# LayerNorm application and the end of quantisation moved from VectorE to GpSimd and ScalarE in a post-norm decoder layer

### What does this kernel compute?

```python
x = layernorm(x + attention(x))          # 16 heads of 16, softmax
x = layernorm(x + expert(x, side, ctx))  # per batch, below
x = layernorm(x + ffn(x))                # silu(x W1') * (x W3'), Hadamard over 1024, W2'

def smooth_quant_linear(x, w):
    s = sqrt(max(amax_x, EPS) / max(amax_w, EPS))   # per channel
    xs, ws = x / s, w * s
    x_scale, w_scale = rowmax|xs| / 127, rowmax|ws| / 127
    x_q = clip(round(xs / x_scale), -127, 127)
    w_q = clip(round(ws / w_scale), -127, 127)
    return x_q @ w_q.T * x_scale * w_scale.T

def expert(x, guw, dw):                  # both weights are inputs, one of each per batch
    gate, up = split(smooth_quant_linear(x, guw))
    return smooth_quant_linear(silu(gate) * up, dw)
```

### Which lines change?

GpSimd applies LayerNorm 2, and LayerNorm 3 of batches 0 to 2, right behind its power; VectorE did so before. The int16 clip on VectorE is gone: GpSimd subtracts the rounding constant from the activation half and ScalarE from the weight half, both writing bfloat16. The rounding of layer 2's activations moves from VectorE to GpSimd too. TensorE waits for both halves. The tables that set the order of work on every engine are new throughout; of them only rows for the steps around the change and for attention are shown, the removed ones first.

```diff
-            "stat1": (23, 64, 97, 134),
-            "pow1": (5, 16, 24, 36),
-            "apply1": (27, 66, 99, 136),
-            "round1": (35, 58, 80, 103),
-            "xround1": (12, 19, 28, 39),
-            "clip1": (39, 77, 112, 144),
-            "qturn1": (54, 85, 119, 151),
-            "round2": (51, 71, 95, 112),
-            "xround2": (61, 94, 126, 155),
-            "clip2": (62, 96, 128, 156),
-            "pre": (65, 101, 132, 158),
-            "stat2": (67, 103, 133, 159),
-            "pow2": (17, 27, 35, 45),
-            "apply2": (69, 106, 135, 160),
-            "turn2": (76, 111, 143, 167),
-            "x2_lo": (72, 109, 138, 162),
-            "residual": ((111,), (140,), (161,)),
-            "pow3": ((29,), (38,), (46,)),
-            "rows": ((116,), (143,), (163,)),
-            "burst": (0, 2, 5, 8, 10, 14, 16, 18, 20, 26, 29, 30, 32, 35, 37, 39, 40, 43, 45, 48, 52, 59, 63, 67, 73, 79, 82, 86, 89, 100, 103, 113, 114, 122, 125, 129, 134),
-            "max": (0, 2, 4, 5, 6, 8, 9, 10, 11, 14, 16, 17, 19, 22, 24, 26, 28, 31, 34, 38, 40, 51, 55, 63, 71, 76, 78, 80, 83, 98, 107, 113),
-            "exp": (8, 10, 12, 16, 18, 20, 21, 22, 25, 26, 27, 28, 30, 31, 33, 38, 44, 47, 50, 54, 57, 60, 64, 68, 74, 76, 79, 82, 87, 91, 93, 97),
-            "pv": (24, 27, 31, 34, 38, 44, 47, 57, 68, 81, 90, 95, 107, 117, 132, 136),
-            "merge": (13, 15, 18, 21, 25, 33, 37, 46, 60, 79, 84, 91, 105, 114, 127, 130),
...
+            "stat1": (24, 58, 92, 123),
+            "pow1": (11, 17, 28, 39),
+            "apply1": (26, 60, 93, 125),
+            "round1": (38, 56, 81, 105),
+            "xround1": (14, 20, 31, 42),
+            "qturn1": (54, 80, 116, 152),
+            "round2": (49, 71, 95, 113),
+            "xround2": (16, 24, 36, 47),
+            "pre": (63, 90, 119, 141),
+            "stat2": (65, 91, 120, 142),
+            "pow2": (19, 27, 38, 49),
+            "turn2": (77, 104, 142, 167),
+            "x2_lo": (69, 94, 122, 144),
+            "residual": ((96,), (124,), (143,)),
+            "pow3": ((30,), (40,), (50,)),
+            "burst": (0, 2, 6, 8, 10, 21, 22, 23, 25, 27, 29, 30, 32, 34, 36, 38, 41, 48, 55, 58, 62, 65, 67, 69, 74, 83, 86, 89, 94, 111, 115, 118, 124, 127, 130, 132, 136),
+            "max": (0, 3, 4, 5, 6, 8, 9, 10, 12, 14, 16, 17, 19, 21, 23, 25, 31, 40, 43, 47, 53, 57, 59, 61, 71, 73, 76, 80, 86, 101, 102, 103),
+            "exp": (15, 16, 17, 20, 21, 22, 23, 25, 26, 28, 29, 33, 37, 43, 46, 47, 48, 50, 53, 54, 61, 64, 67, 70, 78, 83, 87, 89, 92, 94, 97, 100),
+            "pv": (24, 28, 31, 35, 39, 50, 59, 64, 72, 76, 91, 97, 119, 128, 134, 139),
+            "merge": (11, 15, 18, 22, 27, 38, 48, 55, 66, 70, 82, 88, 104, 117, 118, 121),
...
@@ -372,6 +370,23 @@
                 pool.wait_ge(done, value)
                 nc.gpsimd.tensor_tensor(dst, src, exponent, ALU.pow).then_inc(made, 1)
 
+            def round_rows(b, width, rounded, made):
+
+                e = b % 2
+                for i in range(TT):
+                    last = nc.gpsimd.tensor_scalar(scaled[e][:, i, 0:width], scaled[e][:, i, 0:width],
+                                                   qinv[e][:, i:i + 1], ROUND, ALU.mult, ALU.add)
+                last.then_inc(rounded, 1)
+                pool.wait_ge(rounded, b + 1)
+                nc.gpsimd.tensor_scalar(quant[e][:, 0:TT, 0:width], scaled[e][:, 0:TT, 0:width], ROUND, None,
+                                        ALU.subtract).then_inc(made, 1)
+
+            def apply_norm(src, mv, rs, dst, done):
+                for k in range(TT):
+                    last = nc.gpsimd.tensor_scalar(dst[:, k, :], src[:, k, :], mv[:, k, 0:1], rs[:, k:k + 1],
+                                                   ALU.subtract, ALU.mult)
+                last.then_inc(done, 1)
+
             def split_w1(j):
                 pool.wait_ge(w1_hi_made, j + 1)
                 nc.gpsimd.tensor_tensor(w1_lo[:, j, :], w1_raw[:, j % 2, :], w1_hi[:, j, :].bitcast(f32),
@@ -405,14 +420,19 @@
                     power(ratio1, b + 1, ratio[b % 2][:], smooth[b % 2][:, 1, :], half[:], root1)
                 for b in due("xround1", t):
                     pool.wait_ge(inv1, b + 1)
-                    for i in range(TT):
-                        last = nc.gpsimd.tensor_scalar(scaled[b % 2][:, i, :], scaled[b % 2][:, i, :],
-                                                       qinv[b % 2][:, i:i + 1], ROUND, ALU.mult, ALU.add)
-                    last.then_inc(xround1, 1)
+                    round_rows(b, D, xround1, xquant1)
                 for b in due("root2", t):
                     power(ratio2, b + 1, ratio[b % 2][:, 0:1], smooth[b % 2][:, 1, 0:1], half[:, 0:1], root2)
+                for b in due("xround2", t):
+                    pool.wait_ge(inv2, b + 1)
+                    round_rows(b, I, xround2, xquant2)
                 for b in due("pow2", t):
-                    power(var2, b + 1, vareps[b % 2][:], rstd[b % 2][:], minus_half[:], rstd2)
+                    e = b % 2
+                    power(var2, b + 1, vareps[e][:], rstd[e][:], minus_half[:], rstd2)
+                    pool.wait_ge(rstd2, b + 1)
+                    if b >= 2:
+                        pool.wait_ge(ffn_read, b - 1)
+                    apply_norm(mid[e], meanvar[e], rstd[e], x2[e], x2_done)
                 for i in turns("w2_sum", t):
                     sum_w2(i)
                 for j in turns("w2_split", t):
@@ -428,6 +448,10 @@
                                             hidden[:, p % 2, :], hi, ALU.subtract).then_inc(hidden_lo, 1)
                 for b, _p in pieces("pow3", t):
                     power(var3, b + 1, vareps3[:], rstd3[:], minus_half[:], rstd3_made)
+                    pool.wait_ge(rstd3_made, b + 1)
+                    if b:
+                        pool.wait_ge(out_written, 16 * b)
+                    apply_norm(pre3, meanvar3, rstd3, y_sb, y_done)
 
             for t in range(LAST):
                 tick(t)
@@ -489,12 +513,17 @@
             x_high(2)
             read_unit(4)
 
-            def quantise(b, inv, width, made):
+            def quantise(b, inv, width, rounded, made):
+
+                e = b % 2
                 act.wait_ge(inv, b + 1)
                 for i in range(TT, 2 * TT):
-                    last = nc.scalar.activation(scaled[b % 2][:, i, 0:width], scaled[b % 2][:, i, 0:width], ACT.Copy,
-                                                bias=ROUND, scale=qinv[b % 2][:, i:i + 1])
-                last.then_inc(made, 1)
+                    last = nc.scalar.activation(scaled[e][:, i, 0:width], scaled[e][:, i, 0:width], ACT.Copy,
+                                                bias=ROUND, scale=qinv[e][:, i:i + 1])
+                last.then_inc(rounded, 1)
+                act.wait_ge(rounded, b + 1)
+                nc.scalar.activation(quant[e][:, TT:2 * TT, 0:width], scaled[e][:, TT:2 * TT, 0:width], ACT.Copy,
+                                     bias=-ROUND).then_inc(made, 1)
 
             def copy_scales(b, wrow, made):
                 act.wait_ge(wrow, b + 1)
@@ -511,7 +540,7 @@
                 for n in turns("exp", t):
                     exponentials(n)
                 for b in due("round1", t):
-                    quantise(b, inv1, D, round1)
+                    quantise(b, inv1, D, round1, wquant1)
                 for b in due("wcopy1", t):
                     copy_scales(b, wrow1, wcopied1)
                 for b in due("qcopy1", t):
@@ -525,7 +554,7 @@
                     act.wait_ge(gate_copied, NP * (b + 1))
                     nc.scalar.activation(gate[:], gate[:], ACT.Silu).then_inc(gate_silu, 1)
                 for b in due("round2", t):
-                    quantise(b, inv2, I, round2)
+                    quantise(b, inv2, I, round2, wquant2)
                 for b in due("wcopy2", t):
                     copy_scales(b, wrow2, wcopied2)
                 for b in due("qcopy2", t):
...
@@ -700,13 +729,6 @@
                 dve.wait_ge(scale_made, b + 1)
                 nc.vector.reciprocal(qinv[e][:], qscale[e][:]).then_inc(inv_made_, 1)
 
-            def clip(b, done, width, made):
-
-                e = b % 2
-                dve.wait_ge(done, b + 1)
-                low = scaled[e][:].bitcast(i16).rearrange("p t (n two) -> p t n two", two=2)[:, :, 0:width, 0]
-                nc.vector.tensor_scalar(quant[e][:, :, 0:width], low, QMAX, -QMAX, ALU.min, ALU.max).then_inc(made, 1)
-
             def dequantise(e, part):
                 for k in range(TT):
                     last = nc.vector.scalar_tensor_tensor(
@@ -787,9 +809,6 @@
                     scale_both(b, bcast1, x1[b % 2], side_sb[b % 2], D, scaled1)
                 for b in due("qscale1", t):
                     quant_scales(b, scaled1, D, scale1, inv1)
-                for b in due("clip1", t):
-                    dve.wait_ge(xround1, b + 1)
-                    clip(b, round1, D, clip1)
```

(132 more changed lines are left out.)

### What does the profiler show before the change?

One profiled execution on the slowest core, in us unless ns is written; L12 is line 12 of the kernel. 1 busy time (PEld: TensorE's weight loads), 2 busy tenths in 40 slices (PEclk: granted clock), 3 DMA queues, 4 the chain that ended last, 5 costly groups with the idle time before them and its releaser, 6 DMA issues.

```text
span 254.2 us, 4622 instructions
## 1 busy us (share of the span) xinstructions
PE 212.7 (84%) x1860; PEld 172.9 (68%) x1860; DVE 170.9 (67%) x369; ACT 109.5 (43%) x163; POOL 66.3 (26%) x61
## 2 busy tenths in 40 slices
PE   0899999973966579794999999899889878887993
PEld 0888888752634354562977778777759777787992
DVE  4338335368468996899967899964479774775344
ACT  4353355545126347542268452347850234311320
POOL 3030000007974953103000434110233220631001
PEclk9999999999599955899799999999999999999999
DMA  6990000045002020020000010001000010001001
GB/s 206 360 311 3 0 3 0 3 139 203 3 1 85 0 83 3 0 62 3 0 4 0 3 62 3 0 0 44 0 4 0 0 43 3 1 3 41 0 3 41
DMA packets 9718, 10.91 MB, mean 43 GB/s; under 512 B 481, under 2 KB 8929, under 8 KB 9697
## 3 DMA queue, kind: packets, MB, share of 16 engines
q1 hardware_dynamic: 9152, 10.09, 12.2%
q10 hardware_dynamic: 544, 0.52, 0.6%
HBM read 9.57 MB, written 1.05 MB: 42 GB/s over the span
## 4 chain that ended last, share of the span: by engine, by line
PE 65%; DVE 21%; ACT 7%; issue 4%; DMA 2%; POOL 1%; POOLq 0%; DVEq 0%
PE ffn_ps L919 15%; PE score_ps L971 11%; PE mlp_ps L919 10%; PE pv_ps L996 6%; PE ffn_ps L1037 5%; DVE rowmax L721 4%; PE mlp_ps L1021 3%; PE mlp_ps L1065 2%; PE turned_ps L919 2%; PE mlp_ps L1016 2%; PE turned_ps L976 2%; DVE o_pair L756 2%; PE score_ps L1037 2%; DMA wqkv_raw<-in_w_qkv 2%; DVE hidden L862 2%
## 5 line engine op out<-in xcount | busy, mean ns | idle before, releaser
L721 DVE TENSOR_REDUCE rowmax<-score_ps 128x4 f32<-128x1024 f32 x32 | 39.0, 1218 | 22.4 <-PE score_ps L971 22.4
L507 ACT ACTIVATE probs<-turned_ps 128x1024 f32<-128x1024 f32 x32 | 32.8, 1025 | 39.0 <-PE turned_ps L976 38.3
L971 PE MATMUL score_ps<-k_rows,q_rows 32*128 32x256 f32 x256 | 38.7, 421 | 10.3 <-DVE rowmax L721 5.1
L976 PE MATMUL turned_ps<-q_rows,k_rows 32*128 32x256 f32 x256 | 38.7, 422 | 1.3 <-ACT probs L507 1.3
L971 PEld LDWEIGHTS score_ps<-k_rows,q_rows 32*128 32x128 f32 x256 | 24.1, 196 | 18.9 <-issue 16.0
L919 PE MATMUL ffn_ps<-x2t_hi,w_hi 128*128 128x256 f32 x100 | 30.7, 307 | 4.0 <-ACT gate L560 2.2
L919 PE MATMUL ffn_ps<-x2t_lo,w_hi 128*128 128x256 f32 x100 | 28.3, 283 | 0.0
L919 PE MATMUL ffn_ps<-x2t_hi,w_lo 128*128 128x256 f32 x100 | 28.2, 282 | 0.0
L919 PEld LDWEIGHTS ffn_ps<-x2t_hi,w_hi 128*128 128x128 f32 x100 | 19.0, 190 | 8.9 <-ACT gate L560 4.4
L976 PEld LDWEIGHTS turned_ps<-q_rows,k_rows 32*128 32x128 f32 x256 | 23.4, 196 | 2.3 <-issue 1.6
L996 PE MATMUL pv_ps<-probs,v_ext 128*32 128x256 f32 x256 | 18.9, 416 | 5.2 <-DVE q_rows L742 3.5
(11 more groups left out here) (181 smaller groups left out, 548.1 us busy)
## 6 DMA issues: line engine op xcount, KB each, us to landing
w_raw<-in_w_gate_up SPq DMA_DIRECT2D x4, 512.0 KB, 4.6
side_t<-in_side_cols SPq DMA_DIRECT2D x1, 1024.0 KB, 8.7
x_tok<-in_x_rows SPq DMA_DIRECT2D x1, 1024.0 KB, 11.4
side_sb<-in_side_rows SPq DMA_DIRECT2D x4, 256.0 KB, 4.7
w_raw<-in_w_down SPq DMA_DIRECT2D x1, 1024.0 KB, 5.2
out_dram<-y_sb SPq DMA_DIRECT2D x3, 256.0 KB, 2.4
wqkv_raw<-in_w_qkv ACTq DMA_DIRECT2D x2, 256.0 KB, 4.6
xt_raw<-in_x_cols SPq DMA_DIRECT2D x2, 256.0 KB, 4.7
```

The source lines that it names most:

```text
L507: nc.scalar.activation(probs[:, n % RING], turned_ps[:].rearrange("p (i n) -> p i n", i=2), ACT.Exp, scale=SCALE).then_inc(exp_done, 1)
L721: nc.vector.tensor_reduce(out=rowmax[:, b % 2, h:h + 2, :], in_=score_ps[:].rearrange("p (h t n) -> p h t n", h=2, t=TT), axis=AX.X, op=AL ...
L971: last_score = nc.tensor.matmul(score_ps[:, o:o + S], q_rows[rows, b, h // HG, toks], k_rows[rows, b, h // HG, :], start=True, stop=True)
L976: last_turned = nc.tensor.matmul(turned_ps[:, o:o + S], k_rows[rows, b, h // HG, toks], q_rows[rows, b, h // HG, :], start=True, stop=True)
```

### How long did it take before?

| What | Value |
|---|---|
| Time, median of 3 runs | 255.39 us (254.35 to 255.91) |
| The profiled execution's own time; its span | 256.29 us; 254.2 us |
| Busy in the span: PE | 212.7 us (84%) |
| DVE | 170.9 us (67%) |
| ACT | 109.5 us (43%) |
| POOL | 66.3 us (26%) |
| Chain that ended last, by engine | PE 65%, DVE 21%, ACT 7%, issue 4%, DMA 2%, POOL 1% |
| DVE clip pass of layer 2, L708, 128x512, 4 times | 1.7 us busy, mean 422 ns |
| DVE LayerNorm 3 of batches 0 to 2, L662 to y_sb, 128x256, 6 times | 2.4 us busy, mean 436 ns |
| DVE merge pass, L756, 128x128, 16 times | 9.8 us busy, mean 610 ns |
| PE's waits for DVE: x1 or x2 to be turned (L1016) | 3.9 us in 4, the longest 2.0 us |
| PE's waits for DVE: row maxima (L971) | 5.1 us in 6, the longest 1.4 us |

### Did it help?

New time over old: 1.048, so slower.

| | Time, us | Ratio to before |
|---|---|---|
| Before | 254.87 (254.30 to 255.91) | |
| After | 267.14 (265.86 to 270.35) | 1.048, 95% interval 1.0397 to 1.0564 |

A forecast was written before the change was run, and what follows sets the result against it. VectorE was taken to pace the attention between 53 and 130 us; 3 us back there and 0.5 to 1 later, taken as 3.4, gave 255.4 - 3.4 = 252.0 us, range 247.5 to 256.0.

The forecast's parts named there:

- GpSimd at about 0.5 us for 128x256: Moved passes on GpSimd: each taken to cost about 0.5 us for 128x256, from a row of the profile before.
- The latency of a chain hardly moves: Serial chain: two GpSimd passes of 0.5 us replace two of 0.41 and a hand-over; layer 1's quantisation about 0.3 us longer.
- VectorE loses 11.7 us: VectorE sheds LayerNorm 2 (2.9), wide clips (2.8), layer-2 rounding (1.9), narrow clips (1.7), LayerNorm 3 (2.4): 11.7 us.
- 3 us come back in the first stage, 0.5 to 1 later: Of 4.7 us taken off VectorE in the first stage (53 to 130 us), 3 return; 0.5 to 1 in later ones.
- The remade tables fill the gaps: First stage, 53 to 130 us: the new order fills the gaps, so 3 of 4.7 us come back.
- The rival of contention: Three VectorE passes beside new GpSimd work lose 1.7 us each, 257.1 us; no own chance, slower by over 1% 0.15.

### Why was the prediction wrong?

Predicted were 252.0 us, with a range of 247.5 to 256.0; measured were 267.1 us, 12.3 us slower than before instead of 3.4 faster.

**The main cause** is two things together that make each other dearer: the moved GpSimd passes run long, in the serial chain of every batch, and the new order of work. The kernel before took 255.6 us. With the work moved it took 257.5 us with short passes in the old order, 260.0 with short passes in the new order, 260.7 with long passes in the old order, and 267.1 with long passes in the new one, which is the changed kernel. (Short is the same work in other operations, with a small negation on VectorE.) So of the 12.3 us the short form alone gives back 7.1, the old order alone 6.5, and both together 9.6. Counted from the other end, the long form costs 3.2 us by itself and the new order 2.5; the 3.9 us beyond their sum appear only where both are present (an estimate from the intervals of the four ratios puts the uncertainty of this part at some 2.6 us either way). No share of these 3.9 us belongs to one of the two alone.

What moving the work costs even with short passes and the old order is 257.5 against 255.6 us, 1.9 us, and its cause stays open. With the 9.6 us that makes 11.5; the 0.8 us left of the 12.3 are within the spread of the kernel before from call to call (254.9 to 255.7 us). In that kernel one slot, moved by a step, had been worth 4.9 us, so the 1.9 us may be another slot; and its chain holds two VectorE passes over 128x32 that took 3.72 us together beside GpSimd's old passes over 128x1024 (all 16 of them 7.3 us against 3.9 before, while the 16 merge passes fell from 9.8 to 7.9).

```profile
72.90 3.72 DVE shift L762 x2
```

Which part of the new order costs was not settled either; putting batch 3's projection and LayerNorm 1 ahead gave nothing (269.3 us). A candidate that no run tested stands in the traces: every kernel with the new order has 12 loads of function tables on ScalarE, every one with the old order 8, at 1.28 us each. Between 135 and 188 us the chain of the changed kernel passes all eight loads of that stretch, the chain of the kernel before two.

**"GpSimd at about 0.5 us for 128x256."** This step, the price of a moved pass, failed. The 0.50 us row was a multiplication and an addition; the change subtracts. Subtract-then-multiply took 1.22 us. The subtraction over 128x512, which the prediction estimated at 1.0 us from that row, took 1.50 us, and over 128x256 0.86 us. The moved LayerNorm and subtraction passes add up to 26.4 us on GpSimd (9.7 + 7.3 + 6.0 + 3.4), and to 11.7 us in the short form. The Trainium skill's GPSIMD Engine Reference, section Engine selection, calls one-input elementwise work on GpSimd "roughly line-rate". This case's traces come near that for add-then-multiply (0.55 us, where VectorE's subtract-then-multiply took 0.41) and not for subtract-then-multiply (1.22 us).

**"The latency of a chain hardly moves."** This fell with it. A LayerNorm 2 application is 2.44 us where VectorE took about 0.74 for the pair, and all four stand in the chain that ended last. Layer 1's quantisation of the activations took 0.93 + 1.51 = 2.4 us on GpSimd, where the prediction allowed 2.0.

**"VectorE loses 11.7 us."** Right: the groups that went made up 11.7 us. The other 1.3 us of the 13.0 come from passes that stayed and took less in sum, 157.9 us against 159.2.

**"3 us come back in the first stage, 0.5 to 1 later."** Wrong, and the second step that failed. With short passes and the old order VectorE was busy 161.1 us against 170.9, yet the kernel took 257.5 us, 1.9 us more than before where 3.4 less were forecast. (The two terms add up to 3.5 to 4; the forecast took 3.4.) The relief was taken for pace, from a busy share of 61 of 77 us. Nothing in that share said that the chain through the other engines would get any shorter.

**"The remade tables fill the gaps."** Wrong in sign: the tables are the order of work. The new order was slower in each of the three pairs, by 2.5 us with short passes, 6.5 with long ones, and 13.4 with the work left on VectorE (five steps of it in slots chosen by hand).

**The rival of contention.** It had three VectorE passes lose 1.7 us each beside the new GpSimd work, 257.1 us in all. The time came out on its side and past it, but not by its mechanism: the merge pass it was priced on has a mean of 618 ns after and 610 before, and all VectorE passes that stayed took 157.9 us after and 159.2 before.

### What carries over to other kernels?

Before moving a pass to GpSimd, find a row with the same two operations, not only the same size: here add a negated column instead of subtracting, and take a constant off as times 1.0 plus its negative. Price a move by the chain first and by the relieved engine's busy time second: with short passes and the old order VectorE was busy 9.8 us less and the kernel still took 1.9 us longer, while in the new order the long form of GpSimd's passes cost 7.1 us. Test a new order with the work left where it was, and the moved work in the old order: here the new order cost 2.5 us with short passes and the long passes 3.2 us in the old order, but both together 9.6. In a kernel with a fixed order per engine one slot can weigh more than the move: one step earlier on GpSimd was worth 4.1 and 4.9 us.

### What did the runs show of the hardware that was not expected?

- GpSimd scalar passes over 128x256 float32 took 0.55 us for multiply-add and add-multiply, 1.22 us for subtract-multiply and multiply-subtract, and 0.85 to 0.88 us for one addition or one subtraction alone. Over 128x512 into bfloat16, times 1.0 plus a number took 0.62 us and the lone subtraction 1.49 us: two operations were faster than one.
- The new order alternates ScalarE's functions more often, with 12 table loads of 1.283 us against 8. The load follows the activation before it at once and the next activation follows the load at once, as the chain of the changed kernel shows (a load, then the exponentials). The Trainium skill's ScalarE: Activation LUTs, section What ACT_TABLE_LOAD costs, gives the same 1283 ns, and a drain of about 1380 ns more; no such gap shows here. What the four extra loads cost was not measured by itself.

Loads in the chain of the kernel before:

```profile
135.97 1.28 ACT L526
...
175.12 1.28 ACT L523
```

In that of the changed kernel, some of the eight:

```profile
144.45 1.28 ACT L536
145.74 1.03 ACT probs L536
...
183.28 1.28 ACT L552
...
185.01 1.28 ACT L536
```
